# Window counts, degrees on GpSimd and on-chip logits in a four-layer graph network on one core

### What does this kernel compute?

```python
def L0(x):                       # degree-normalised aggregation, with self loops
    deg = segment_sum(1, dst) + 1
    dinv = rsqrt(deg)
    return relu(segment_sum((x @ W)[src] * dinv[src] * dinv[dst], dst) + self_loop + b)

def L2(x):                       # alpha is needed for the first n = 3125 edges only
    xt = (x @ weight).reshape(-1, 4, 64)
    alpha_l = einsum('ehd,hd->eh', xt[src], attn_l)
    alpha_r = einsum('ehd,hd->eh', xt[dst], attn_r)
    alpha = softmax(leaky_relu(alpha_l + alpha_r, 0.01), axis=1)
    tmp = einsum('nh,nhd->nd', alpha[:n], xt[dst[:n]])
    return broadcast(tmp over the heads)

x = layernorm(x + L0(x)); x = layernorm(x + L1(x))   # L1: attention over the edges of a target
x = layernorm(x + L2(x)); x = layernorm(x + L3(x))   # L3: mean over neighbours, two products
```

### What was edited?

The prelude now counts edges for each window of 16 targets and not for each target: a one-hot of the window in its tile (8 values of an edge) and a one-hot of the tile (26) are multiplied by 26 matmuls of 128 x 416, two halves among the first products x @ W; VectorE takes each lane's own part out, and the prefix sums are taken from that. The old counting remains only in a branch for unsorted edges, which these inputs do not take. The degrees come from the gathered work items on GpSimd: for each of the 16 places of a window it compares the targets and adds up by halves, and TensorE puts the sums into place with five matmuls after the table of counts is done; square root, reciprocal and the scaling of the first layer's rows move there. In the third layer `al_table` and its gathers go; one-hots of the source lanes are made on VectorE, transposed on TensorE, copied by ScalarE, multiplied with the logits, and VectorE takes the own tile's part out. Some semaphores are shared, and some scratch areas lie elsewhere.

```diff
+        win_d = within(acc[1], 1664, [IP, IC, P])
+        lane8_i = within(acc[1], 6512, [P, 2], I32)
+        lane8 = within(acc[1], 6514, [P, 2])
+        same_row = within(acc[1], 6516, [P, P // WIN * 2])
+        win_sums = within(acc[1], 6540, [P, NT])
+        own_rows = within(aux, 512, [P, P // WIN * 2, NT])
+        win_hot = mask[:].rearrange("p s g d -> p (s g d)").bitcast(BF16)[:, 0:NW * (P // WIN)]
+        span_i = within(acc[1], 2304, [IP, 2, IC], I32)
+        span_parts = within(acc[1], 2314, [IP, 2, IC])
+        same_cell = within(ring, 960, [IP, 2, IC, P])
+        item_deg = within(acc[1], 2324, [IP, WIN, IC])
+        item_win = within(acc[1], 2404, [IP, IC, P // WIN])
+        item_tile = within(acc[1], 2444, [IP, IC, NT])
+        item_node = within(acc[1], 2574, [IP, IC, P // WIN, WIN])
         win_ok = within(aux, 3584, [IP, IC, P])
...
                 sp.wait_ge(evacuated, p * 2 + (L2P * NT + 4))
                 sp.dma_start(l2_table.rearrange("(t p) f -> p t f", p=P)[:, bass.ds(p * 2, 2), :],
                              acc[0][:, bass.ds(p * 2, 2), :]).then_inc(l2_stored, 16)
-            with nc.allow_non_contiguous_dma(reason="16 bytes of each node, once"):
-                store(al_table, acc[0][:, :, D + H:AW], l2_stored)
...
@@ -650,16 +668,39 @@
                 pool.wait_ge(edge_put, 16 * (FULL_ROWS + 1))
 
 
-            pool.wait_ge(wins_known, 1)
+            pool.wait_ge(jidx_ready, 1)
             for g in range(IC):
                 pool.indirect_dma_start(out=win_rows_i[:, g, :], out_offset=None, in_=edge_rows,
                                         in_offset=bass.IndirectOffsetOnAxis(ap=win_jidx[:, g:g + 1], axis=0),
                                         ).then_inc(win_rows_got, 16)
-            pool.wait_ge(jidx_ready, 1)
+            pool.wait_ge(jidx_ready, 2)
             for g in range(4):
                 pool.indirect_dma_start(out=work_i[:, g, :], out_offset=None, in_=edge_rows,
                                         in_offset=bass.IndirectOffsetOnAxis(ap=jidx[:, g:g + 1], axis=0),
                                         ).then_inc(rows_got, 16)
+            pool.wait_ge(item_parts, 2)
+            steps = 0
+
+            def then(ins):
+                nonlocal steps
+                steps += 1
+                ins.then_inc(cells_same, 1)
+                pool.wait_ge(cells_same, steps)
+
+            for d in range(0, WIN, 2):
+                for n in range(2):
+                    ins = pool.tensor_scalar(same_cell[:, n, :, :], win_d, float(d + n), None, ALU.is_equal)
+                then(ins)
+                half = P // 2
+                while half > 1:
+                    then(pool.tensor_tensor(same_cell[:, :, :, 0:half], same_cell[:, :, :, 0:half],
+                                            same_cell[:, :, :, half:2 * half], ALU.add))
+                    half //= 2
+                then(pool.tensor_tensor(item_deg[:, d:d + 2, :], same_cell[:, :, :, 0], same_cell[:, :, :, 1], ALU.add))
+            for g in range(IC):
+                shape3 = [IP, P // WIN, WIN]
+                pool.tensor_tensor(item_node[:, g, :, :], item_deg[:, :, g].unsqueeze(1).to_broadcast(shape3),
+                                   item_win[:, g, :].unsqueeze(2).to_broadcast(shape3), ALU.mult).then_inc(deg_ready, 1)
             pool.wait_ge(meta_ready, 1)
 
             pool.sem_inc(kept, 2)
@@ -697,13 +738,10 @@
 
             pipeline(pool, [(5, add_bias), (0, keep(1, L2P))])
 
-            pool.wait_ge(l2_stored, 16 * (NPAIR + 1))
+            pool.wait_ge(l2_stored, 16 * NPAIR)
             for t in range(USED):
                 pool.indirect_dma_start(out=acc[1][:, t, :], out_offset=None, in_=l2_table,
                                         in_offset=bass.IndirectOffsetOnAxis(ap=l2_idx[:, 1, t:t + 1], axis=0),
-                                        ).then_inc(l2_got, 16)
-                pool.indirect_dma_start(out=ral[:, t, :], out_offset=None, in_=al_table,
-                                        in_offset=bass.IndirectOffsetOnAxis(ap=l2_idx[:, 0, t:t + 1], axis=0),
                                         ).then_inc(l2_got, 16)
             with pool.Fori(0, NPAIR) as p:
                 for a in range(2):
...
@@ -746,14 +784,6 @@
                     nc.scalar.copy(one(acc[0], p * 2 + a), ps[:, 2 + a, 0:D]).then_inc(evacuated, 1)
 
             pipeline(act, [(-2, xw_out), (-1, turned_out(XW)), (0, to_stage)])
-            act.wait_ge(deg_ready, 1)
-            nc.scalar.activation(dsq[:], deg[:], ACT.Sqrt, bias=ones[:, 0:1]).then_inc(deg_rooted, 1)
-            act.wait_ge(dinv_ready, 1)
-            act.wait_ge(evacuated, 2 + NT)
-
-            for t in range(HALF, NT):
-                nc.scalar.mul(acc[0][:, t, 0:D], acc[0][:, t, 0:D], dinv[:, t:t + 1]).then_inc(y0_ready, 1)
-
             blocks_out(0, lambda g: turnedT[:, g, :])
 
 
@@ -769,6 +799,12 @@
                     nc.scalar.copy(early_strips[(t + 1) % 2][:, :, n * WIN:(n + 1) * WIN],
                                    bank.rearrange("p (h d) -> p h d", d=WIN))
                     nc.scalar.mul(bank, bank, 0.0).then_inc(emptied, 1)
+            act.wait_ge(deg_full, 1)
+            nc.scalar.activation(dsq[:], ps[:, 2, 0:NT], ACT.Sqrt, bias=ones[:, 0:1]).then_inc(deg_rooted, 1)
+            act.wait_ge(dinv_ready, 1)
+            act.wait_ge(evacuated, 2 + NT)
+            for t in range(HALF, NT):
+                nc.scalar.mul(acc[0][:, t, 0:D], acc[0][:, t, 0:D], dinv[:, t:t + 1]).then_inc(y0_ready, 1)
 
             def deviation(u, src, place=lambda p: p):
...
+            for g, tiles_of in enumerate(FOUR_TILES):
+                act.wait_ge(al_turned, g + 1)
+                if g >= 2:
+                    act.wait_ge(al_found, g - 1)
+                n = len(tiles_of)
+                nc.scalar.copy(maskT[:, g % 2 * QUAD:g % 2 * QUAD + n, :],
+                               ps[:, 6 + g % 2, 0:n * P].rearrange("p (t e) -> p t e", e=P)).then_inc(al_copied, 1)
             act.wait_ge(l2_logits, 1)
             nc.scalar.activation(alpha[:], ral[:], ACT.Exp).then_inc(l2_exps, 1)
...
-            def counts(first, last):
-                def step(p):
-                    for group in range(first, last + 1):
-                        count(p, group)
-                return step
-
-            pipeline(pe, [(0, turn(XW)), (0, counts(0, 1)), (-1, product(XW, w_sb, 0, D)), (0, counts(2, 3))])
-            pe.matmul(ps[:, 7, 0:NT], zero_b, zero_b[:, 0:NT], start=False, stop=True,
-                      skip_group_check=True).then_inc(deg_full, 1)
-
-            pe.wait_ge(deg_ready, 1)
-            pe.matmul(ps[:, 6, 0:NT], ones[:], deg[:], start=True, stop=True)
-            pe.wait_ge(below_ready, 1)
-            for n in range(P // WIN - 1):
-                mm = pe.matmul(ps[:, 5, n * NT:(n + 1) * NT], below[:, n, :], deg[:], start=True, stop=True)
-            mm.then_inc(cum_ready, 1)
-
-            pe.wait_ge(falls_ready, 1)
-            pe.matmul(ps[:, 6, NT:NT + 1], ones[0:ROWS // 4, :], falls_of[0:ROWS // 4, :], start=True,
-                      stop=True).then_inc(cum_ready, 1)
+            def count_windows(half):
+
+                rows = 2 * P // WIN
+                pe.wait_ge(wins_hot, half + 2)
+                for g in range(half * NW // rows // 2, (half + 1) * NW // rows // 2):
+                    mm = pe.matmul(ps[:, 7, 0:rows * NT], win_hot[:, g * P:(g + 1) * P],
+                                   in_tile[:, g * rows:(g + 1) * rows, :].rearrange("p a b -> p (a b)"),
+                                   start=g == 0, stop=g == NW // rows - 1)
+                mm.then_inc(cum_ready, 1)
+
+            def add_windows():
+                pe.wait_ge(sums_ready, 1)
+                pe.matmul(ps[:, 6, 0:NT], ones[:], win_sums, start=True, stop=True)
+                for n in range(P // WIN - 1):
+                    mm = pe.matmul(ps[:, 5, n * NT:(n + 1) * NT], below[:, n, :], win_sums, start=True, stop=True)
+                mm.then_inc(cum_ready, 1)
+                pe.wait_ge(falls_ready, 1)
+                pe.matmul(ps[:, 6, NT:NT + 1], ones[0:ROWS // 4, :], falls_of[0:ROWS // 4, :], start=True,
+                          stop=True).then_inc(cum_ready, 1)
+
+            turn_x, product_x = turn(XW), product(XW, w_sb, 0, D)
+            for i in range(NPAIR + 1):
+                if i < NPAIR:
+                    turn_x(i)
+                if i == 2:
+                    count_windows(0)
+                if i == 3:
+                    count_windows(1)
+                if i == 4:
+                    add_windows()
+                if i >= 1:
+                    product_x(i - 1)
...
             pe.wait_ge(emptied, BANKS + WINS)
+            pe.wait_ge(deg_ready, IC)
+            for g in range(IC):
+                mm = pe.matmul(ps[:, 2, 0:NT], item_node[:, g, :, :].rearrange("p n d -> p (n d)"), item_tile[:, g, :],
```

(219 more changed lines are left out.)

### What does the profiler show before the change?

One profiled execution on the slowest core, in us unless ns is written; L12 is line 12 of the kernel. 1 busy time (PEld: TensorE's weight loads), 2 busy tenths in 40 slices (PEclk: granted clock), 3 DMA queues, 4 the chain that ended last, 5 costly groups with the idle time before them and its releaser, 6 DMA issues.

```text
span 2022.5 us, 26623 instructions
## 1 busy us (share of the span) xinstructions
PE 1486.6 (74%) x6327; PEld 1102.1 (54%) x6327; DVE 1295.8 (64%) x3141; ACT 795.3 (39%) x2714; POOL 537.6 (27%) x582
## 2 busy tenths in 40 slices
PE   5854556579999999577777787877504307999998
PEld 3632222257777777345555555555203205788887
DVE  7567999973443443479999999999678208211111
ACT  1222777720110110037766677776657306300000
POOL 0000000000000000377777777775005362100000
PEclk9666988989999999769999989999756758999999
DMA  4001343435676675488777777777330210899884
GB/s 166 0 8 50 163 195 163 185 139 197 234 279 236 231 277 216 129 256 248 243 239 239 236 231 239 242 239 218 119 66 33 57 49 0 162 172 168 162 162 81
DMA packets 201572, 340.19 MB, mean 168 GB/s; under 512 B 33489, under 2 KB 137179, under 8 KB 195291
## 3 DMA queue, kind: packets, MB, share of 16 engines
q1 hardware_dynamic: 165739, 225.23, 37.4%
q0 software_dynamic: 35712, 113.55, 18.5%
HBM read 236.31 MB, written 99.66 MB: 166 GB/s over the span
## 4 chain that ended last, share of the span: by engine, by line
PE 47%; DVE 29%; issue 14%; ACT 4%; DVEq 3%; POOL 2%; DMA 1%; ACTq 1%; SPq 0%; POOLq 0%
PE ps L1144 13%; PE ps L1036 12%; PE ps L1072 5%; DVE mask L1380 4%; DVE acc L1567 4%; DVE pairs L1392 4%; DVE maskT L1392 4%; PE ps L1083 3%; PE ps L1015 3%; PE ps L1019 2%; DVE maskT L1522 2%; ACT arena L829 2%; DVE pairs L1543 1%; PE ps L912 1%; POOL arena L679 1%
## 5 line engine op out<-in xcount | busy, mean ns | idle before, releaser
L679 POOL DMA_INDIRECT arena<-vq_table,srcT x416 | 417.6, 1004 | 170.3 <-issue 91.8
L829 ACT ACTIVATE arena<-arena 128x64 f32<-128x64 f32 x1664 | 398.5, 334 | 0.4
L1072 PE MATMUL ps<-aux,maskT 128*128 x832 | 245.4, 422 | 53.9 <-DVE maskT L1522 47.4
L1083 PE MATMUL ps<-arena,mask 128*128 128x260 f32 x832 | 258.0, 426 | 30.9 <-DVE acc L1567 17.5
L1144 PE MATMUL ps<-acc,arena 128*128 128x257 f32 x1250 | 271.1, 380 | 0.5 <-DVEq L1778 0.5
L1036 PE MATMUL ps<-acc,arena 128*128 128x256 f32 x1150 | 259.7, 379 | 0.0
L1144 PEld LDWEIGHTS ps<-acc,arena 128*128 128x128 f32 x1250 | 237.4, 190 | 34.2 <-DVEq L1778 0.9
L1036 PEld LDWEIGHTS ps<-acc,arena 128*128 128x128 f32 x1150 | 216.7, 190 | 48.5 <-issue 22.5
L1072 PEld LDWEIGHTS ps<-aux,maskT 128*128 128x128 f32 x832 | 162.7, 207 | 118.9 <-issue 97.9
L1083 PEld LDWEIGHTS ps<-arena,mask 128*128 128x128 f32 x832 | 163.8, 209 | 85.9 <-ACT arena L829 41.6
L668 POOL COPY arena<-stage_xT 128x256 f32<-128x256 f32 x26 | 10.4, 400 | 650.3 <-ACT stage_xT L795 649.1
(11 more groups left out here) (334 smaller groups left out, 2116.3 us busy)
## 6 DMA issues: line engine op xcount, KB each, us to landing
arena<-counts SPq DMA_DIRECT2D x96, 400.0 KB, 7.1
counts_t<-aux SPq DMA_DIRECT2D x23, 1600.0 KB, 5.2
arena<-counts_t SPq DMA_DIRECT2D x23, 1600.0 KB, 7.4
pairs<-dst_rows SPq DMA_DIRECT2D x104, 256.0 KB, 4.7
counts<-mask SPq DMA_DIRECT2D x50, 400.0 KB, 5.0
counts<-maskT SPq DMA_DIRECT2D x25, 400.0 KB, 5.2
counts<-pairs SPq DMA_DIRECT2D x25, 400.0 KB, 5.3
vq_table<-arena SPq DMA_DIRECT2D x26, 256.0 KB, 2.0
```

Source lines behind the costliest of these rows:

```text
L679: pool.indirect_dma_start(out=slots[:, i % SLOTS, :], out_offset=None, in_=vq_table, in_offset=bass.IndirectOffsetOnAxis(ap=srcT[:, i:i + ...
L829: ins = nc.scalar.mul(rows, rows, slots[:, i % SLOTS, D + h:D + h + 1])
L1072: mm = pe.matmul(ps[:, q % 3, n * D:(n + 1) * D], maskT[:, s % 2 * QUAD + q % 2 * 2 + n, :], aux[:, bass.ds(tiles[q % 4 * 2 + n], 1), :].r ...
L1083: pe.matmul(ps[:, 3 + i % 3, 0:D + H], mask[:, i // GRP % 2, i % GRP, :], slots[:, i % SLOTS, 0:D + H], start=True, stop=True).then_inc(v_ ...
```

### How fast was the old version?

| | |
|---|---|
| median of 3 runs | 2023.42 us (2023.06 to 2025.19) |
| profiled execution, own time | 2024.03 us |
| its span in the trace | 2022.5 us |
| busy PE / DVE / ACT / POOL | 1486.6 / 1295.8 / 795.3 / 537.6 us |
| mean granted TensorE clock | 0.875 of full speed |
| chain that ended last | PE 47%, DVE 29%, issue 14%, ACT 4% |

### Faster or slower?

Faster: a run takes 4.1% less time than it did.

The changed kernel takes 1941.13 us (median of 4 runs, 1939.33 to 1947.19), against 2023.47 us for the kernel before in the same comparison: ratio 0.9594, 95% interval 0.9582 to 0.9606, so 82 us less. The forecast was 1929 us, range 1898 to 1965.

The account below looks back on a forecast made before the run. Two stretches were taken to lie whole on the path setting the end: the layout's wait for degrees and the third layer's 50 gathers. 78 + 39 - 8 - 15 = 94 us saved gave 1929 us, range 1898 to 1965.

Parts of the forecast that it names:

- The layout: Prelude: with 26 window matmuls among the first products, the layout may begin at about 50 us instead of about 132.
- The products x @ W: Prelude: no longer slowed by counting, they may end last, a few us after the layout wants their banks; saving 78 us.
- The third layer: Ahead of the last layer: 25 gathers and the store wait go, replacement products end before the remaining gathers; saving 39 us.
- Root, reciprocal and scaling: Between the count table and the first layer: this moved work stands exposed, giving back about 8 us.
- GpSimd's rounds: Beside the count table: eight rounds, about 60 us of work, slow VectorE; 15 us lost, 0 to 45 possible.
- The rival: GpSimd's rounds outlast the count table, holding the first layer back over 100 us: some 2035 us; chance of slower 0.03.

### Why was the prediction right, and which terms it mis-sized?

The main cause is that the counting no longer holds the layout. Counting per target kept VectorE and TensorE passing one-hots to each other until about 122 us, and the prefix sums, with which the layout begins, came at 132.6; counting per window of 16 takes 26 matmuls of 5.7 us in all, and the sums begin at 43.2. With 19.0 us lost again in the layout, the table of counts begins 70.4 us sooner. The new prelude alone, with the third layer put back as it was, took 1980.3 us beside 2026.6 for the kernel before, a ratio of 0.9776: 45 us. The second cause is the third layer. With both parts the ratio was 0.9594, so the products in place of the small table and its 25 gathers are worth the other 37 us.

The forecast was a gain of 78 us up to the table of counts and 39 in the third layer, less 8 for work moved behind the table and 15 for GpSimd's work beside VectorE: 94 us. Point by point:

- The layout was to begin at about 50 us in place of 132. It began at 43.2, a gain of 89 where 82 was reckoned.
- The products x @ W were to end last, a few us after the layout wants their banks, which left a saving of 78 us. The mechanism was right, the size was not: VectorE was ready for them at 64.7 us, and the last product was out at 80.5, as they go at 3.9 us a pair. The small matmuls that spread the windows' numbers stand behind all products in TensorE's order, which the forecast did not name, and made the wait 16.6 us; the saving to the table's start was 70.4. With these matmuls among the products, and VectorE's wait for the last product moved behind the work that does not need it, the table began 9.3 us sooner, and 4.2 us of waiting for the products were left.
- The third layer was to save 39 us, as the products that replace the small table's gathers hide behind the 25 gathers that stay. The gap shrank by 37.9 us, and VectorE still waited 19.3 us for the gathers after the last product. Right. The rows behind it add up to 43.6 us (they show 24 of the 25 gathers); of that, 6.2 us of waiting for a store stay, now the larger table's.
- Root, reciprocal and scaling were to stand exposed for about 8 us. The first layer's matmul begins 8.4 us after the table's last matmul, where it was 1.0 before; to the first store of turned counts, where the paths meet again, the loss is 6.2. Right.
- GpSimd's rounds were to cost VectorE 15 us, with 0 to 45 as possible. The mechanism was right, the size was short: 21.9 us. No row stood behind the 15. The rounds kept GpSimd busy for 74 us and not 60: the forecast went by the number of values, which gives 3.6 us for the additions of 10 to 80 values, and these took 14.5. Of GpSimd's work 57.8 us lay beside the table, and each us of it cost VectorE 0.4: without the rounds the stage took 231.7 us, with them 254.8, with the rounds run twice 285.8.
- The rival, that the rounds outlast the whole table and hold the first layer back, did not come: GpSimd was done at 177.1 us, the table at 369.9.

The two terms that were short make up 14.5 us (78 to 70.4, 15 to 21.9). The last layer, 4.2 us shorter for a reason that stays open (TensorE's waits ahead of its first products fell from 10.4 to 6.8 us), and small terms gave some back, so the time came 12 us above the forecast and inside its range. That is in part luck: the layout's start came 7 us sooner than reckoned, which hid a part of the longer wait in the layout, and the last layer's gain was not forecast.

The Trainium skill, SBUF — State Buffer, section Who interferes with whom, says that GpSimd shares a pair of ports with VectorE, that VectorE uses it in its fast two-port modes (a `tensor_scalar` can) or with two inputs from SBUF, and that whoever comes second waits for the whole instruction of the other. The trace agrees on the comparisons of the table's stage (four in 1.02 us alone, in 2.89 beside GpSimd) and on a subtraction with two inputs, 0.69 us before and 1.91 beside GpSimd. The one-hots of 1024 values, with two inputs from SBUF as well, went from 1216 ns only to 1228 on average; one of them took 1.72. Beside them it was GpSimd that waited: its addition of 20 values, 0.22 us while VectorE was idle, took 1.08 when it began inside a one-hot, and ended 0.07 us after it (163.68 to 164.76, the one-hot 163.40 to 164.69).

### What carries over to other kernels?

When a long to-and-fro is taken out, look for what stood harmlessly behind it: small operations at the end of another engine's program order, and waits for all of some work placed ahead of steps that do not need it. Here both now held VectorE for 16.6 us. Work moved to GpSimd is off the path only by name if VectorE paces the stage beside it; here each us of it cost 0.4 us, and a kernel with the rounds doubled is a quick way to measure that price. A gather that only picks a few values from a table that is still on chip can be a product of one-hots, if that ends ahead of the gathers which stay.

### What did the runs show of the hardware that was not expected?

TensorE's granted clock fell where VectorE was slowed: over the first 57 us of the table it was 0.62 of full speed beside GpSimd's rounds, with 91 matmuls made, and 0.97 without them, with 152. That TensorE's slower feeding lowered it is a reading of these rows and not shown by itself. The stage's length answers to the rounds (231.7, 254.8 and 285.8 us with none, one and two passes), and VectorE was busy in 253.4 of the 254.8.

GpSimd's additions of 640 values took 1.68 us on average beside VectorE's work, and 1.53 for one while VectorE was idle (at 108.67 us); in the kernel before, with GpSimd idle, VectorE took 0.83 us for an addition of as many. The Trainium skill, GPSIMD Engine Reference, section Key points, puts VectorE at about twice GpSimd's speed for work by elements; the trace agrees, at 1.85 by the two undisturbed times.
